# Graph attention on one core: rows of five slots instead of eight, sort output kept in order, queries and one-hots made ahead

**Profile.** The page is one execution under the profiler, slowest core; times in us unless marked ns, Lnnn a source line. Parts: engine busy times, 40 slices in busy tenths (PEclk is TensorE's granted clock), DMA queues, the critical chain, the costliest instruction groups (busy, mean ns, idle before and its releaser), DMA issues. The chain is left out here.

```text
span 4117.9 us, 62855 instructions
## 1 busy us (share of the span) xinstructions
PE 2977.7 (72%) x15164; PEld 2429.6 (59%) x15164; DVE 3162.2 (77%) x5852; ACT 1441.5 (35%) x5685; POOL 2029.9 (49%) x2064
## 2 busy tenths in 40 slices
PE   1454367777777777777777777777775888888888
PEld 1443345665656566666656566655664677677776
DVE  9999878888888888888888888888873555655655
ACT  2232234433434444333444333334441222222232
POOL 1000077777777777777777777777760000000000
PEclk9766668888787878878887878888787999998999
DMA  3211166666666666666666666666642000000000
GB/s 104 83 67 41 60 175 175 175 175 175 174 173 174 174 175 175 175 175 174 174 174 175 175 174 175 174 175 174 174 127 58 23 20 17 22 20 17 22 17 13
DMA packets 356503, 504.62 MB, mean 123 GB/s; under 512 B 149002, under 2 KB 224300, under 8 KB 356447
## 3 DMA queue, kind: packets, MB, share of 16 engines
q0 software_dynamic: 156800, 409.93, 34.8%
q1 hardware_dynamic: 199647, 94.03, 8.3%
HBM read 574.37 MB, written 33.39 MB: 148 GB/s over the span
## 5 line engine op out<-in xcount | busy, mean ns | idle before, releaser
L638 POOL DMA_INDIRECT att_kv<-kv_rows,att_idx x1960 | 1958.4, 999 | 598.5 <-issue 580.8
L759 PE MATMUL att_sums_ps<-att_onehot,att_ev 128*128 128x128 f32 x7840 | 1290.0, 332 | 0.0
L759 PEld LDWEIGHTS att_sums_ps<-att_onehot,att_ev 128*128 128x128 f32 x7840 | 1184.5, 239 | 78.0 <-issue 74.4
L702 DVE TENSOR_TENSOR att_prod<-att_kv,att_row_ps 128x2048 f32<-128x2048 f32 x245 | 560.5, 2288 | 392.0 <-DMA att_kv<-kv_rows,att_idx 391.9
L712 DVE TENSOR_REDUCE att_raw<-att_prod 128x64 f32<-128x2048 f32 x245 | 558.1, 2278 | 0.0
L665 DVE TENSOR_TENSOR att_ev<-att_kv,att_e_ps 128x512 f32<-128x512 f32 x490 | 527.2, 1076 | 7.7 <-issue 6.4
L1085 POOL TENSOR_TENSOR mlp_rstd<-mlp_var,mlp_minus_half 125x2 f32<-125x2 f32 x75 | 51.9, 692 | 947.3 <-DVE mlp_var L1123 947.3
L828 ACT ACTIVATE att_ev<-att_kv,att_e_act 128x32 f32<-128x32 f32 x1960 | 442.3, 308 | 65.8 <-PE att_sums_ps L762 55.7
L800 PE MATMUL att_maxT_ps<-ident,att_rowmax 128*8 128x128 f32 x245 | 69.0, 282 | 411.2 <-DVE att_rowmax L726 410.9
L821 ACT ACTIVATE att_e_ps<-att_shifted 128x64 f32<-128x64 f32 x245 | 55.8, 228 | 884.9 <-DVE att_shifted L656 884.9
L800 PEld LDWEIGHTS att_maxT_ps<-ident,att_rowmax 128*8 128x8 f32 x245 | 20.6, 84 | 450.1 <-issue 416.3
(11 more groups left out here) (186 smaller groups left out, 4474.8 us busy)
## 6 DMA issues: line engine op xcount, KB each, us to landing
att_kv<-kv_rows,att_idx POOLq DMA_INDIRECT x1960
att_q<-q_rows SPq DMA_DIRECT2D x245, 128.0 KB, 3.3
kv_rows<-order_qkv SPq DMA_DIRECT2D x48, 256.0 KB, 2.0
mlp_h<-h_rows SPq DMA_DIRECT2D x25, 250.0 KB
mlp_xr<-in_x_dram SPq DMA_DIRECT2D x25, 250.0 KB
out_dram<-mlp_res SPq DMA_DIRECT2D x25, 250.0 KB
order_h<-in_x_dram SPq DMA_DIRECT2D x6, 1024.0 KB
q_rows<-order_qkv SPq DMA_DIRECT2D x48, 128.0 KB, 1.7
```

What stands on the lines that cost most here:

```text
L638: pool.indirect_dma_start(out=kv[b][:, j, :], out_offset=None, in_=K.kv_dram, in_offset=bass.IndirectOffsetOnAxis(ap=idx[:, u, j:j + 1], a ...
L702: nc.vector.tensor_tensor(prod[:], kv[b][:, :, 0:D], q_ps.unsqueeze(1).to_broadcast([P, SL, D]), ALU.mult).then_inc(multiplied, 1)
L759: nc.tensor.matmul(att_ps[u % 2][:, k, :], ev[u % 2][:, j, k * P:(k + 1) * P], onehot[:, b, :], start=j == 0, stop=j == SL - 1)
```

**Old kernel.**

| | us |
|---|---|
| time, median of 3 runs (4119.73 to 4121.76) | 4120.16 |
| the profiled execution's own time | 4119.62 |
| its span in the trace | 4117.9 |
| busy: vector engine | 3162.2 (77%) |
| busy: TensorE matmul | 2977.7 (72%) |
| busy: GpSimd | 2029.9 (49%) |
| busy: ScalarE | 1441.5 (35%) |

**Reference program.**

```python
qkv = (node_embeddings @ W_qkv).reshape(nV, N, 3 * H)
q, k, v = jnp.split(qkv, 3, axis=-1)
scores = jnp.einsum('phi,phi->ph', q[src], k[dst]) / jnp.sqrt(jnp.float32(H))
m = jax.ops.segment_max(scores, src, num_segments=nV)
e = jnp.exp(scores - m[src])
denom = jax.ops.segment_sum(e, src, num_segments=nV)
w = e / denom[src]
wv = w[:, :, None] * v[dst]
att = jax.ops.segment_sum(wv, src, num_segments=nV).reshape(nV, N * H)
pre = _layer_norm(att @ W_o + node_embeddings, ln1_g, ln1_b)
...
x = x + _L0_gnn_ref(_layernorm(x, axis=-1), edge_index_t, ...)
x = x + _L0_ffn_ref(_layernorm(x, axis=-1)[None], ...)[0]
```

**Modification.** A row has five slots, and each node five pads. The last compare of the sort writes its results in the order of the list, so that no last transpose is needed; the node of each row is picked from the sorted keys by five masked sums and written to the node table in order. Offsets of rows within a tile are made once, for all tiles, with one matmul. In the attention the query matmul runs one tile ahead with two PSUM buffers, the one-hot two tiles ahead with eight buffers; the pads are marked on ScalarE; two small operations of the maximum become one, two fade matmuls one; the buffers of gathered rows use memory that the first function has filled, and are not cleared; the gathers' row bound lies in a register.

```diff
--- before.py
+++ after.py
@@ -18,17 +18,17 @@
         s.TAIL = nodes - (s.BLK - 1) * s.P
         s.EC = -(-edges // s.P)
         s.WHOLE = edges // s.P
-        s.SL = 8
+        s.SL = 5
...
@@ -268,26 +277,45 @@
                 now = 1 - now
                 for a in range(2):
                     compare(xs[now], xs[1 - now], x_bit(1), a * HALF, HALF)
-                    compare(xs[1 - now], xs[now], x_bit(0), a * HALF, HALF)
                     if k < TOP:
+                        compare(xs[1 - now], xs[now], x_bit(0), a * HALF, HALF)
                         half = xs[now][:, a * HALF:(a + 1) * HALF]
                         then(scale(half, signs[:, k - FREE:k - FREE + 1]))
-                    dve.sem_inc(x_done, 1)
+                        dve.sem_inc(x_done, 1)
+                    else:
+                        last = xs[1 - now][:, a * HALF:(a + 1) * HALF].rearrange("p (b u t) -> p b u t", u=2, t=2)
+                        line = lin[:].rearrange("p (b h u t) -> p h b u t", h=2, u=2, t=2)[:, a]
+                        nc.vector.tensor_tensor(line[:, :, :, 0], last[:, :, :, 0], last[:, :, :, 1], ALU.min)
+                        then(nc.vector.tensor_tensor(line[:, :, :, 1], last[:, :, :, 0], last[:, :, :, 1], ALU.max))
                 assert now == 0
-            dve.wait_ge(landed, 8 * (TOP - FREE) + 4)
-            key = ys[0][:].bitcast(I32)[:, 0:T * SL]
-            nc.vector.tensor_scalar(node_i[:], key.rearrange("p (t s) -> p t s", s=SL)[:, :, SL - 1], S.NODE_SHIFT,
-                                    S.LOW, ALU.arith_shift_right, ALU.bitwise_and).then_inc(nodes, 1)
-            nc.vector.tensor_single_scalar(slot, key, S.LOW, ALU.bitwise_and).then_inc(slots, 1)
-            dve.wait_ge(nodes, 1)
-            nc.vector.tensor_single_scalar(node_f[:], node_i[:], float(S.V - 1), ALU.min).then_inc(nodes, 1)
+            nc.vector.tensor_single_scalar(slot, lin[:].bitcast(I32), S.LOW, ALU.bitwise_and).then_inc(slots, 1)
+            dve.wait_ge(ident_ok, 7)
+            for i in range(SL):
+                marked = nc.vector.tensor_reduce(ends[:, i:i + 1], K.ident[:, i:P:SL], AX.X, ALU.add)
+            then(marked)
+            for i in range(SL):
+                mine = lin[:, ENDS[i]:L:SL]
+                into = row_key[:, 0:COUNTS[i]]
+                if i == 0:
+                    if COUNTS[i] < R:
+                        nc.vector.memset(row_key[:, COUNTS[i]:R], 0.0)
+                    then(nc.vector.tensor_scalar(into, mine, ends[:, i:i + 1], None, ALU.mult))
+                else:
+                    then(nc.vector.scalar_tensor_tensor(out=into, in0=mine, scalar=ends[:, i:i + 1], in1=into,
+                                                        op0=ALU.mult, op1=ALU.add))
+            then(nc.vector.tensor_scalar(row_i[:], row_key[:].bitcast(I32), S.NODE_SHIFT, S.LOW,
+                                         ALU.arith_shift_right, ALU.bitwise_and))
+            nc.vector.tensor_single_scalar(row_f[:], row_i[:], float(S.V - 1), ALU.min).then_inc(row_nodes, 1)
+            dve.wait_ge(rows_in, 16 * len(CHUNKS))
+            then(nc.vector.tensor_tensor(flag[:], tile_rows[:, :, 1:P + 1], tile_rows[:, :, 0:P], ALU.not_equal))
+            nc.vector.tensor_single_scalar(flag[:], flag[:], S.NEG, ALU.mult).then_inc(flags, 1)
             dve.wait_ge(nodes_turned, 1)
-            nc.vector.tensor_copy(node_r[0:T0, 0, :], node_ps[0:T0, 0, :])
-            nc.vector.tensor_copy(node_r[0:T1, 1, :], node_ps[0:T1, 1, :]).then_inc(rows_ok, 1)
-            dve.wait_ge(nodes_in, 32)
-            then(nc.vector.tensor_tensor(flag[:], here[:], above[:], ALU.not_equal))
-            nc.vector.tensor_single_scalar(flag[:], flag[:], S.NEG, ALU.mult).then_inc(flags, 1)
+            nc.vector.tensor_copy(node_f[:], node_ps[:].rearrange("p c t -> p (c t)")[:, 0:T]).then_inc(nodes_ok, 1)
+            dve.wait_ge(nodes_ok, 1)
+            nc.vector.tensor_copy(K.first_i[:], node_f[0:1, :])
+            dve.wait_ge(firsts, 1)
+            then(nc.vector.tensor_tensor(K.local[:], node_f[:], first_ps[:], ALU.subtract))
...
-            sp.dma_start(K.slot_table, slot).then_inc(slots_out, 16)
-            sp.wait_ge(nodes_out, 48)
-            sp.dma_start(here[:], K.node_table[1:1 + S.ROWS].rearrange("(p c) -> p c", p=P)).then_inc(nodes_in, 16)
-            sp.dma_start(above[:], K.node_table[0:S.ROWS].rearrange("(p c) -> p c", p=P)).then_inc(nodes_in, 16)
+            table = K.slot_table.rearrange("(p c) -> p c", p=P)
+            sp.dma_start(table, slot).then_inc(slots_out, 16)
+            sp.wait_ge(row_nodes, 1)
+            table = K.node_table[1:1 + S.GROUPS * L].rearrange("(g r) -> g r", r=L)
+            for i in range(SL):
+                count = len(range(i, P, SL))
+                sp.dma_start(table[0:count, STARTS[i]:STARTS[i] + COUNTS[i]], row_f[i:P:SL, 0:COUNTS[i]])\
+                  .then_inc(nodes_out, 16)
+            sp.wait_ge(nodes_out, 16 * (SL + 1))
+            for c, (t0, rows) in enumerate(CHUNKS):
+                sp.dma_start(tile_rows[0:rows, c, :],
+                             bass.AP(K.node_table.tensor, t0 * P, [[P, rows], [1, P + 1]])).then_inc(rows_in, 16)
             sp.wait_ge(flags, 1)
-            sp.dma_start(K.flag_table[0:S.ROWS].rearrange("(p c) -> p c", p=P), flag[:]).then_inc(flags_out, 16)
+            for c, (t0, rows) in enumerate(CHUNKS):
+                sp.dma_start(K.flag_table[t0 * P:(t0 + rows) * P].rearrange("(t p) -> t p", p=P), flag[0:rows, c, :])\
+                  .then_inc(flags_out, 16)
...
 def build_attention(nc, S, K):
-
-
     P, D, H, SL, NB, MB, T = S.P, S.D, S.H, S.SL, S.NB, S.MB, S.RT
+    H2 = 2 * H
...
-        flags = sb("flags", [H, MB, P + 1], F32)
-        kv = [sb(f"kv{b}", [P, SL, 2 * D], F32) for b in range(NB)]
+        flags = sb("flags", [H2, MB, P + 1], F32)
+        kv = [K.big[:, b * KV:(b + 1) * KV].rearrange("p (s c) -> p s c", s=SL) for b in range(NB)]
...
-        local = sb("local", [P, NB], F32)
-        onehot = sb("onehot", [P, NB, P], F32)
-        absent = sb("absent", [P, SL], F32)
+        onehot = sb("onehot", [P, MB, P], F32)
...
-        score = sb("score", [P, NB, SL, H], F32)
-        rawmax = sb("rawmax", [P, H], F32)
...
+        q_ps = [pb(f"q_ps{k}", [P, D], F32) for k in range(2)]
+        hot_ps = pb("hot_ps", [P, P + 2], F32)
+        hotT_ps, fade_ps = hot_ps[:, 0:P], hot_ps[:, P:P + 2]
+        max_ps = pb("max_ps", [P, P + H], F32)
+        maxT_ps, top_ps = max_ps[0:H2, 0:P], max_ps[:, P:P + H]
...
-                sp.dma_start(node[:, u:u + 1], K.node_table[bass.ds(t * P + 1, P)].rearrange("(p o) -> p o", o=1))\
-                  .then_inc(tabled[u], 16)
-                sp.dma_start(first_node[:, u:u + 1],
-                             K.node_table[bass.ds(t * P + 1, 1)].rearrange("(p o) -> p o", o=1).to_broadcast([P, 1]))\
+                    sp.wait_ge(absents, t - MB + 1)
+                    sp.sem_inc(turns_sp, 1)
+                    sp.wait_ge(dropped, t - MB + 1)
+                    sp.sem_inc(turns_sp, 1)
+                sp.dma_start(idx[:, u, :], K.slot_table[bass.ds(t * P * SL, P * SL)].rearrange("(p s) -> p s", s=SL))\
                   .then_inc(tabled[u], 16)
                 sp.dma_start(flags[:, u, :],
-                             K.flag_table[bass.ds(t * P, P + 1)].rearrange("(o c) -> o c", o=1).to_broadcast([H, P + 1]))\
+                             K.flag_table[bass.ds(t * P, P + 1)].rearrange("(o c) -> o c", o=1).to_broadcast([H2, P + 1]))\
                   .then_inc(tabled[u], 16)
...
@@ -638,23 +660,40 @@
                     pool.indirect_dma_start(
                         out=kv[b][:, j, :], out_offset=None, in_=K.kv_dram,
                         in_offset=bass.IndirectOffsetOnAxis(ap=idx[:, u, j:j + 1], axis=0),
-                        bounds_check=S.V - 1, oob_is_err=False).then_inc(gathered[b], 16)
+                        bounds_check=last_row, oob_is_err=False).then_inc(gathered[b], 16)
...
             def one_hot(i, u):
-                t, b = MB * i + u, u % NB
-                dve.wait_ge(locals_, t + 1)
-                if has(i, u, NB):
-                    dve.wait_ge(summed, t - NB + 1)
-                nc.vector.tensor_scalar(onehot[:, b, :], K.iota_f[:], local[:, b:b + 1], None, ALU.is_equal)\
+                t = MB * i + u
+                if has(i, u, MB):
...
-            offsets(0, 0)
             one_hot(0, 0)
+            one_hot(0, 1)
             def step(i, u):
-                t, b = MB * i + u, u % NB
-                pb_, pi, pu = (u - 1) % NB, *before(i, u)
+                t, b, pb_ = MB * i + u, u % NB, (u - 1) % NB
+                back = before(i, u)
                 if has(i, u, 2):
-                    weigh(*before(pi, pu), False)
+                    weigh(*before(i, u, 2), False)
                 dve.wait_ge(gathered[b], GATHERS * (turn(i, u) + 1))
-                if not starts(i, u):
+                if has(i, u, 1):
```

(264 more changed lines are left out.)

61 lines of the change are left out of this document (20 added, 41 removed).

**After the run.** Run time went down by 4.3%.

The changed kernel takes 3943.11 us (median of 4 runs, 3940.32 to 3946.99) against 4119.94 us (median of 4): ratio 0.957, 95% interval 0.955 to 0.959. The prediction was 3922 us. The spans differ by 3942.1 - 4117.9 = -175.8 us.

The account below looks back on a forecast made before the run. The prediction took GpSimd's gathers to bound the attention stage, with the dense stage unchanged and the work ahead cancelling: 4120 - 198 = 3922 us, range 3850 to 4010 us.

Parts of the forecast that it names:

- A gather takes the same time whatever share of its rows is padding: Attention stage, GpSimd: a gather's time, 999 ns before the change, was claimed not to depend on its padding.
- The stage is 1,810 x 1.303 = 2,358 us, 198 us less: Attention stage: lasts as long as its gathers, 1,810 instead of 1,960, so 2,358 us instead of 2,556 us.
- GpSimd stays the longest, by one microsecond: Attention, per tile: GpSimd needs 6.5 us, the vector engine about 5.5 us, so GpSimd still sets the pace.
- Product, reduction and weighting: Vector engine, per tile: shrink to five eighths (first two) and four sevenths (last), from 6.72 to 4.08 us.
- three small operations: Vector engine, per tile: three operations of about 0.2 us each were expected to go.
- ScalarE 4.4 us, TensorE 5.5 us a tile: Attention, per tile: ScalarE rises from 4.14 us with the pad marks; TensorE falls from 7.77 us with fewer sum matmuls.
- What goes and comes ahead of the stage cancels: Before the first gather: last turn and buffer clearing go, row keys, five table writes, three reads come; net zero.
- Loading the row bound once brings nothing: Gaps between GpSimd's gathers: a bound kept in a register may shorten them, but nothing was counted for it.
- The other way: the chain per tile needs over 7.06 us: Attention: small dependent steps per tile set the pace; at 7.3 us a tile, 4207 us; slower outcome given 0.06.

**Why the prediction was right.**

The main cause of the gain is the number of gathers. GpSimd issues one every 1.30 us, and all else in the attention goes at its pace. Five slots and five pads make 1,810 gathers instead of 1,960, and the stage from the first to the last gather fell from 2555.8 to 2375.1 us, by 180.7 us; less the 5.0 us by which it starts later, that is the gain of 175.8 us. With rows of eight put back alone the kernel took 4129.45 us, and nothing of the gain was left. The data moved are no reason for the gain, since they stayed the same: 200,000 rows of 2 KB are 409.6 MB, and the page shows for the gathers' queue (packets, MB, share of the DMA engines), before and after:

```profile
q0 software_dynamic: 156800, 409.93, 34.8%
q0 software_dynamic: 144800, 409.84, 36.1%
```

The time is 21 us above the 3922 us forecast: about 17 us come from the stage and 5 us from what stands ahead of it.

- *A gather takes the same time whatever share of its rows is padding.* Right within 0.6% for the two shares measured: 1005 ns against 999, though the share of real slots rose from 200,000 of 250,880 to 200,000 of 231,680. The Trainium skill (Perfetto Trace Analysis, DMA Instruction — SWDGE (GPSIMD)) says that the end which the profile gives such a DMA is that of the descriptors, not of the data's movement. The trace agrees: in the second tile of the changed kernel the last gather's instruction ended at 531.01 us, and the product waited for its rows until 533.53 us.
- *The stage is 1,810 x 1.303 = 2,358 us, 198 us less.* It was 2375.1 us, 17 us longer. (The sum priced a gather of the old stage at 1.304 us; at one price for both the 150 gathers are worth 196 us, not 198.) Busy time of the gathers is 1818.2 us where 1,810 x 0.999 gives 1,808, so 10 us come from some gathers that took longer, told in the last section; 2.2 us are small constants that GpSimd makes behind the first tile (522.55 to 524.77 us). The remaining 5 us are gaps, among them waits for buffers: 37.5 us in 112 such waits, of which 112 ordinary gaps of 0.30 us make 33.6.
- *GpSimd stays the longest, by one microsecond.* It does stay the longest, but by a sixth of that. The vector engine's work was estimated at 5.5 us a tile (its own terms add up to 5.4) and is 946.26 / 159 = 5.95 (159 tiles from 1500 to 2542 us); with the fifth gather left out it needed 6.39 us a tile with its waits, against the 6.56 us of the changed kernel. That this miss did not show in the time is luck: some 0.2 us more a tile, and the vector engine would have set the pace. The term was mis-sized in two places. Product, reduction and weighting did not shrink to five eighths and four sevenths: they take 1476 + 1485 + 2 x 674 ns, 4.31 us where 4.08 was put. And three small operations were taken off at their mean durations, 0.57 us together, though in the trace the durations of short instructions overlap: what an instruction costs there is the distance from its start to the next. The kernel before, vector engine (start us, us):

```profile
2008.25 0.17 DVE L708 TENSOR_SCALAR att_absent<-att_idx 128x8 f32<-128x8 int32 x1
2008.32 0.15 DVE L679 TENSOR_TENSOR att_local<-att_node,att_first_node 128x1 f32<-128x1 int32 x1
2008.39 2.28 DVE L712 TENSOR_REDUCE att_raw<-att_prod 128x64 f32<-128x2048 f32 x1
```

  Two of the three, 0.17 and 0.15 us long, hold up the next instruction by 0.07 us each, and the third, 0.17 us long, by 0.08 us (2001.14 to 2001.22 us): some 0.2 us in place of 0.57.
- *ScalarE 4.4 us, TensorE 5.5 us a tile.* ScalarE has 710.35 / 159 = 4.47 us, as forecast. TensorE has 791.29 / 159 = 4.98, half a microsecond less: a sum matmul took 304 instead of 332 ns, and the mean granted clock of the stretch was 0.91 instead of 0.81.
- *What goes and comes ahead of the stage cancels.* Missed by 5.0 us. The last turn and the clearing went, but the row nodes now go through five writes, three reads and four flag writes. SyncE's queue in the changed kernel (start us, us):

```profile
498.36 3.91 SPq L483 DMA_DIRECT2D node_table<-order_row_f  x5
503.91 1.17 SPq L487 DMA_DIRECT2D order_tile_rows<-node_table  x3
509.19 1.15 SPq L491 DMA_DIRECT2D flag_table<-order_flag  x3
510.39 0.43 SPq L493 DMA_DIRECT2D flag_table<-order_flag  x1
513.16 0.36 SPq L632 DMA_DIRECT2D att_idx<-slot_table  x1
```

  The first index read of the attention starts at 513.16 us, where the kernel before started it at 506.47.
- *Loading the row bound once brings nothing.* The gap before a gather is 0.30 us in both traces.
- *The other way: the chain per tile needs over 7.06 us.* It did not happen, a tile took 6.56 us; but such a time was near, by a step that the prediction did not name. With the query matmul put back into its own tile, where it starts only behind the scans and the transpose of the tile before, a tile took 7.14 us and the kernel 4162.7 us. So the two parts belong together: rows of five bring the gain, and the shift ahead lets the vector engine keep up.

**What to carry to other kernels.**

Where one engine issues a fixed-price instruction per slice, count the slices, padding included; but finer tiles repeat every fixed cost, so take each other engine's time per tile from the distance of starts, not from sums of mean durations. A part that brings nothing without another, here the queries made ahead with rows of eight, may still be what lets that other part pay. To see how much is left behind the limiting engine, take some of its work away: here only 61 of 474 us would have come out.

**What was not expected of the hardware.**

ScalarE stands still once in every turn of the loop of eight tiles. Its timeline in the changed kernel:

```profile
1994.45 0.29 ACT L926 ACTIVATE att_fade<-att_half_mask,att_drop 16x2 f32<-16x2 f32 x1 [1.16 <-DVE att_drop L769]
1997.52 0.28 ACT L877 ACTIVATE att_hotT<-att_hot_ps 128x128 f32<-128x128 f32 x1 [2.77 <-issue]
```

There are 20 such stops, 57.9 us, in the stretch of 1042 us that holds 20 turns; the vector engine waits for exponentials there (45.4 us in 23 waits). The page's queue of instruction DMAs, changed kernel:

```profile
q14 instruction: 242, 1.98, 0.2%
```

The kernel before, whose loop takes eight tiles as well, has 32 packets there, and ScalarE has no such stop in the same stretch but one of 1.4 us. 210 more, over 44 turns, are about 4.8 a turn. With rows of eight put back in the changed kernel there are 171 packets, 139 more over 29 turns, again about 4.8 a turn. The Trainium skill (Runtime: NRT & Kernel Launch, Instruction fetch mechanics) says that a taken branch to a target outside the two blocks held makes the engine fetch it before it goes on. The stops and packets agree with it, but no run tried a shorter loop, and the rows do not say whose instructions the packets held. GpSimd's pace hides nearly all of these stops in the changed kernel: its 52 waits for the vector engine come to 17.3 us, of which ordinary gaps of 0.30 us make 15.6.

The gathers are 6 ns longer in the mean because few of them are much longer. They are those that start just behind the second of the two scans with which the vector engine finds the maxima. The changed kernel (start us, us):

```profile
1340.79 0.41 DVE L766 TENSOR_TENSOR_SCAN att_top<-att_flags,att_upto 16x128 f32<-16x128 f32 x1
...
1340.85 1.16 POOL L660 DMA_INDIRECT big<-kv_rows,att_idx  x1 [0.31 <-issue]
```

From 540 to 2890 us, 91 of 1,794 gathers start 0.03 to 0.17 us behind the start of that scan; they took 1.05 to 1.18 us, 1.12 in the mean, and all the others 0.998 in the mean. That makes 11 us, where the kernel before has 16 such gathers and 1 us. Without the fifth gather 281 of 1,432 gathers started there, again with 1.12 us in the mean. What holds them up is not shown.
